# Moving the output bias addition on GpSimd from the middle of a step to its end, in a fused cross-attention and expert-FFN kernel

## The diff under test

GpSimd's bias addition on `xres` leaves its place between the q_lo and k_lo subtractions. Element b's addition used to be made in step b+1; it is now the last work of GpSimd in step b, behind the roots and the products of the key normalisation. The waits, the operands and the semaphore that it raises are the same.

```diff
-        def output_bias(m):
-
-            pool.wait_ge(r_ld, 16 * (m + 1))
-            pool.wait_ge(wo_ld, 32)
-            pool.tensor_tensor(xres[:, :, :], xres[:, :, :],
-                               bo_b[:, :].unsqueeze(1).broadcast_to([P, T, D]),
-                               ALU.add).then_inc(res_rdy, 1)
-
...
                 dca_keys(b + 1)
-            if step in WOUT:
-                output_bias(b - 1)
-            if step in KEYED:
                 k_low(b + 1)
             if step in PROJ:
                 for k in range(T):
...
             if step in STATS and step != "p0":
                 row_root(b + 4)
+            if step in ATTN:
+
+                pool.wait_ge(r_ld, 16 * (b + 1))
+                pool.wait_ge(wo_ld, 32)
+                pool.tensor_tensor(xres[:, :, :], xres[:, :, :],
+                                   bo_b[:, :].unsqueeze(1).broadcast_to([P, T, D]),
+                                   ALU.add).then_inc(res_rdy, 1)
```

## The program it belongs to

```python
# B, S, D = 16, 256, 512
q = _ln((x @ Wq + bq).reshape(b, s1, H, HD), qn_w, qn_b)      # x is layer-normed here
k = _ln(kv[..., :HD], kn_w, kn_b)
ctx = _attn(q, k, v)
ctx = ctx + _attn(q, k_dca, v_dca)                            # two softmaxes
attention = ctx @ Wo + bo                                     # bo: the output bias
x = x + attention                                             # residual
x = x + ffn(layernorm(x))
```

## Where the time went without the edit

| | value |
|---|---|
| median of 3 runs | 1036.18 us (1035.73 to 1036.28) |
| profiled execution's own time | 1035.73 us |
| its span | 1033.9 us |
| TensorE busy | 921.0 us (89%) |
| VectorE busy | 751.6 us (73%) |
| ScalarE busy | 594.2 us (57%) |
| GpSimd busy | 393.3 us (38%) |
| bias addition (L543), 16 times | 2351/2356/2367 ns (min/median/max) |
| q_hi cast (L1084), 16 times | 660/682/684 ns |
| TensorE's idle time ended by ScalarE's exponentials (L700 <- L870) | 24.8 us |

### Profiler output for the unedited kernel

The page is one execution under the profiler, slowest core; times in us unless marked ns, Lnnn a source line. Parts: engine busy times, 40 slices in busy tenths (PEclk is TensorE's granted clock), DMA queues, the critical chain, the costliest instruction groups (busy, mean ns, idle before and its releaser), DMA issues. The chain is left out here.

```text
span 1033.9 us, 17572 instructions
## 1 busy us (share of the span) xinstructions
PE 921.0 (89%) x5148; PEld 658.4 (64%) x5148; DVE 751.6 (73%) x1723; ACT 594.2 (57%) x1627; POOL 393.3 (38%) x277
## 2 busy tenths in 40 slices
PE   4587999999999999999999995761799999999998
PEld 2354665665665565565665563441699898998987
DVE  6756777777777777777777674526878878788784
ACT  2337977977977977977977975735323223232231
POOL 4954754654654664664664562000000000000000
PEclk9788999999999999999999998875899999999999
DMA  9356436437437536536436525573011111111111
GB/s 277 84 136 157 107 112 169 120 106 175 117 101 175 123 99 172 127 98 178 114 109 163 123 69 142 175 237 131 21 63 49 52 61 61 61 43 58 61 41 42
DMA packets 54589, 116.55 MB, mean 113 GB/s; under 512 B 11992, under 2 KB 20568, under 8 KB 54296
## 3 DMA queue, kind: packets, MB, share of 16 engines
q1 hardware_dynamic: 53416, 115.29, 40.4%
q10 hardware_dynamic: 816, 0.79, 0.3%
q0 software_dynamic: 320, 0.02, 0.2%
HBM read 47.24 MB, written 17.30 MB: 62 GB/s over the span
## 5 line engine op out<-in xcount | busy, mean ns | idle before, releaser
L512 POOL TENSOR_TENSOR vs<-vs,neg_half 128x16 f32<-128x16 f32 x66 | 197.4, 3007 | 194.3 <-DVE vs L998 194.2
L870 ACT ACTIVATE sc<-sc,nm 128x240 f32<-128x240 f32 x512 | 226.5, 461 | 21.5 <-DVE ed L1040 21.5
L1035 DVE TENSOR_REDUCE pm<-sc 128x64 f32<-128x1024 f32 x128 | 156.6, 1224 | 53.0 <-PE sc L700 49.7
L879 ACT ACTIVATE pt<-sc 128x1024 f32<-128x1024 f32 x128 | 124.2, 1024 | 43.1 <-PE sc L721 43.1
L1529 ACT ACTIVATE hb<-hb 128x352 f32<-128x352 f32 x64 | 31.9, 498 | 186.6 <-DVE hb L1585 186.6
L651 PE MATMUL ring<-wq,xT 128*128 128x512 f32 x256 | 119.1, 609 | 8.9 <-ACT xT L847 4.2
L700 PE MATMUL sc<-KS,QS 96*128 96x256 f32 x512 | 102.6, 324 | 24.8 <-ACT sc L870 24.8
L753 PE MATMUL ring<-wo,ot 128*128 128x512 f32 x256 | 122.1, 601 | 0.7 <-DVE ot L1096 0.7
L700 PEld LDWEIGHTS sc<-KS,QS 96*128 96x128 f32 x512 | 73.0, 194 | 76.2 <-ACT sc L870 59.1
L870 ACT ACTIVATION_READ_ACCUMULATOR sc<-sc,nm 128x1 f32 x512 | 119.5, 233 | 0.0
L721 PE MATMUL sc<-QS,KS 100*128 100x256 f32 x512 | 81.9, 303 | 13.3 <-DMA QS<-s_lo 12.5
(11 more groups left out here) (154 smaller groups left out, 1844.0 us busy)
## 6 DMA issues: line engine op xcount, KB each, us to landing
QS<-q_hi SPq DMA_DIRECT2D x128, 128.0 KB, 2.3
KS<-k_hi SPq DMA_DIRECT2D x128, 128.0 KB, 2.4
xin<-in_x_dram SPq DMA_DIRECT2D x16, 512.0 KB, 3.5
QS<-q_lo SPq DMA_DIRECT2D x64, 128.0 KB, 2.3
KS<-k_lo SPq DMA_DIRECT2D x64, 128.0 KB, 2.3
xres<-in_x_dram SPq DMA_DIRECT2D x16, 512.0 KB, 3.3
x_scratch<-xres SPq DMA_DIRECT2D x16, 512.0 KB, 3.9
x<-x_scratch SPq DMA_DIRECT2D x16, 512.0 KB, 3.3
```

The costliest lines, as they stand in the source:

```text
L512: pool.tensor_tensor(w, w, neg_half[0:rows, :], ALU.pow).then_inc(rstd, 1)
L870: last = act.activation(s, s, ACT.Exp, bias=nm[:, t, h:h + 1], accum_out=den[:, t, h:h + 1])
L879: act.activation(pt[g % 2][:, (p % 2) * 2:(p % 2) * 2 + 2, :], sc[p % 2][:, :, :], ACT.Exp).then_inc(sc_evac[p % 2], 1)
L1035: dve.tensor_reduce(pieces, s.rearrange("p h (c n) -> p h c n", n=DCA), AX_X, ALU.max, negate=True).then_inc(g_max, 1)
```

## Measured

Slower: a run takes 1.1% more time than it did.

The changed kernel took 1048.39 us (median of 4 runs, 1046.88 to 1048.72), against 1035.95 us (4 runs, 1034.3 to 1036.28) before: a ratio of 1.0113, 95% interval 1.0096 to 1.0132. It is slower by about 12 us. Three more runs of it on record took 1044.93, 1047.07 and 1048.71 us; the last is the profiled one. Its span is 1046.9 us; the mean granted clock is 0.959, as before.

What follows compares the result with a forecast made beforehand. The score rounds were taken to bound the kernel, with two banks passing through VectorE, ScalarE and TensorE. Fourteen steps of 0.9 us were put at 12 us, lowered to 11 us for absorption: 1047 us, range 1035.8 to 1051.

Steps and rivals of the forecast that it cites:

- The old place: On GpSimd ahead of the k_lo subtraction: removing the 2.36 us addition gains nothing, as GpSimd idled 2.20 us there for k_hi.
- wait for the addition's end: On VectorE at the new place: the q_hi cast, 0.68 us for 1,024 elements, waits until GpSimd's addition ends.
- one weak sign: On GpSimd: a 0.70 us power took 1.04 us beside a VectorE product of two SBUF inputs, a trace of mutual disturbance.
- The overlap: At the new place: the q_hi cast starts about 1.2 us into GpSimd's addition, and 1.15 us of overlap remain.
- a slack of 0.26 us: ScalarE's next exponentials start 0.26 us after VectorE's data, so about 0.9 us of the 1.15 passes into the rounds.
- The sum of 14 steps: Over the score rounds: fourteen steps at 0.9 us each, written as 12 us of added time.
- absorption: Later in a step: some of the 12 us may be absorbed, so 11 us was taken.
- The way to no change: Cast and addition run side by side undisturbed, q_lo slips 1.1 us into slack, time stays 1036 us; chance of same 0.32.

## Looking back

### Why the prediction was right

The main cause: in 14 steps VectorE's q_hi cast now meets GpSimd's bias addition, ends only 0.55 us behind the addition's end, and takes 1.72 us in the mean instead of 0.68 us. This wait passes through the score rounds and makes the attention phase 11 us longer. With one wait added so that the addition starts only after the cast, in the same new place, the casts took 0.68 us and the kernel 1036.67 us, against 1048.39 us with the move alone and 1035.63 us before.

Point by point:

- The old place was said to be free, because GpSimd idled behind it until VectorE's k_hi cast. Right: with no addition at all the kernel took 1036.04 us, and GpSimd's wait for the k_hi cast grew by 32 us, the time of 14 additions.
- The cast was expected to wait for the addition's end. Right: it ends 0.55 or 0.56 us behind the addition in all 14 steps, whether it started 0.78 or 1.75 us into it. That step of the argument rested on one weak sign, a GpSimd power of 0.70 us that took 1.04 us beside a VectorE product, and could have failed. It holds for the cast and not for every VectorE instruction: with the cast made by a reduction that takes 1.21 us with or without the addition, the kernel took 1039.03 us.
- The overlap was put at 1.15 us, from an average arrival 1.2 us into the addition, and taken whole as the delay. The arrival was right, 1.20 us in the mean of 14. The casts are 1.04 us longer in the mean, 14.1 us over the first 13: since they end 0.55 us behind the addition and not a whole 0.68 us, the delay is 0.13 us shorter than the overlap.
- About 0.9 us of each delay was expected to pass into the score rounds, behind a slack of 0.26 us. Measured: the first 13 delays are 1.08 us in the mean, and 0.85 us a step passed, 79% of them; 1.08 us less 0.26 us would be 0.82 us.
- The sum of 14 steps at 0.9 us was written as 12 us; it is 12.6 us. It was then lowered to 11 us for absorption, and no row stood behind that size. Measured: 11.06 us from the first to the last of the 14 casts, which are 13 steps; the wait of the last cast (0.49 us) no longer shows, as both kernels take 418.2 us behind it. That the 11 us fit this closely is in part luck.
- The forecast 1047 us stands against 1048.39 us. Part of what remains can be start-up: in the profiled executions 1.9 us of the difference lie ahead of the first moved addition, where TensorE's granted clock was 0.50 from 75 to 80 us in the changed kernel and 1.00 before. In four other kernels measured the start-up varied by 2.2 us (116.12 to 118.29 us).
- The way to no change was that cast and addition run undisturbed side by side. With the move alone that did not happen in any of the 14 steps; it is how the reduction in the cast's place behaves.

The Trainium skill, "SBUF — State Buffer", section "Who interferes with whom", says that a copy or cast in a two-port mode and a GpSimd instruction exclude each other, whoever starts first, while a reduction never contends; the runs agree with both halves (in the mean the cast took 1.72 us beside the addition and 0.68 us alone, and the reduction 1.21 us either way).

### What to carry to other kernels

Idle time on an engine isn't a safe place in itself: look at which instructions of the neighbour fall into it. Here the free slot had a fast fp32 SBUF-to-SBUF cast of VectorE in it, and the old one, 4 us later in the step that was read, had only reductions and small additions of score data. Before a streaming GpSimd instruction is moved, line up both timelines; where the two must be neighbours, make the addition wait for the cast (1036.67 us), or split it in two (1040.59 us), rather than let it start 1 us ahead of a cast on the critical chain (1048.39 us).

### What the runs showed of the hardware beyond that

The exclusion goes both ways (with the addition split in two, the second piece waited for the cast, and the two took 2.96 us instead of 2.52 us), and it also takes in very small instructions. In the opening of the changed kernel a VectorE operation on 16 elements took 0.95 us instead of the 0.18 us that it took in the kernel before, where it met no product, and ended (42.30 us) when the first of two GpSimd products was over, which ran one behind the other from 41.23 us and took 2.06 us in all:

```profile
41.35 0.95 DVE L994 TENSOR_SCALAR vs<-vs 128x16 f32<-128x16 f32 x1
```

```profile
41.23 2.06 POOL L536 TENSOR_TENSOR kb<-kb,vs 128x512 f32<-128x512 f32 x2
```

A long GpSimd instruction doesn't always hold VectorE up, however. In the kernel before, a cast runs inside the first of two powers on 16 elements (each about 2.88 us long) and takes only 0.66 us:

```profile
42.34 5.76 POOL L512 TENSOR_TENSOR vs<-vs,neg_half 128x16 f32<-128x16 f32 x2
```

```profile
43.89 0.66 DVE L1084 CAST q_hi<-qf 128x1024 fp32r<-128x1024 f32 x1
```

Where the cast falls seems to matter. In the opening of the changed kernel the same cast ran from 45.94 to 46.60 us, across the end of the first power (43.25 + 2.88 = 46.13 us), and the two powers took 6.11 us instead of 5.76 us; they took 6.11 us in three other kernels measured too, where the cast fell in the same way. With the reduction in the cast's place (45.95 to 47.14 us) they took 5.76 us again. The powers and the cast of the changed kernel, then the powers and the reduction:

```profile
43.25 6.11 POOL L512 TENSOR_TENSOR vs<-vs,neg_half 128x16 f32<-128x16 f32 x2
```

```profile
45.94 0.66 DVE L1080 CAST q_hi<-qf 128x1024 fp32r<-128x1024 f32 x1
```

```profile
43.26 5.76 POOL L512 TENSOR_TENSOR vs<-vs,neg_half 128x16 f32<-128x16 f32 x2
```

```profile
45.95 1.19 DVE L1080 TENSOR_REDUCE q_hi<-qf 128x1024 fp32r<-128x1024 f32 x1
```

The Trainium skill, "SBUF — State Buffer", section "Who interferes with whom", has the pair of ports held for the whole GpSimd instruction; for this power the measurement differs, and it decides. That a power with few elements computes for most of its time and touches SBUF only at its start and end would explain both cases, but no run tried it by itself.
